# Second attention of a two-layer transformer: scores earlier in a step, and the keys' correction feature from a product with a constant matrix on TensorE

## What was changed

On TensorE the order of a step becomes: transpose of x1, project, the new product, shifts, scores, add_state, mix, transposes of q and k, routing sums, qkv, transpose of x2, gates. The tiles that stages take move accordingly: project, add_state, mix, the transpose of x2, gates and what follows them handle a tile one later in the same step, and the transposes of q and k too. ScalarE's and VectorE's stages are put in the order and at the leads that this needs. The keys' feature 0 was made on VectorE by a head sum, a scaled difference and a product; now `twice_keys` multiplies the transposed keys by the constant matrix 2 I - (ones within a head), which gives 2 k_i - sum in bank 6, and one VectorE product with k finishes it. Since that shares bank 6 with z, mix waits for this product.

```diff
--- before.py
+++ after.py
@@ -41,7 +41,8 @@
 C_PAD = C_TOKEN + TOKENS // P
 JOBS = (ROUTED, ROUTED + SHARED)
 C_OWN = C_PAD + ROWS // P
-NC_COLS = C_OWN + 4
+C_TWICE = C_OWN + 4
+NC_COLS = C_TWICE + 128
 
 
 R_QKV0, R_O0, R_QKV1, R_GATE = 0, 384, 512, 896
@@ -122,7 +123,6 @@
         recs = sb("recs", [P, 3, 2])
         turned = sb("turned", [P, 2, 2 * D])
         scaled = sb("scaled", [P, 2, 2 * D])
-        ksum = sb("ksum", [P, 2, H])
         cyclic = sb("cyclic", [P, 2, H, DH + NDIFF - 1])
         keysT = sb("keysT", [P, P])
         queriesT = sb("queriesT", [P, 4, P])
@@ -170,7 +170,7 @@
                      "a0_num a0_y a0_t3 a0_yT a0_o a0_ln2 a0_t4 a0_x2T a0_gate a0_dmax "
                      "a0_p a0_mask a0_pre a0_idx a0_scat0 a0_scat1 "
                      "a1_mv a1_std a1_ln1 a1_t1 a1_xT a1_qkv a1_qv a1_hsum a1_hstd a1_rope a1_high a1_plain "
-                     "a1_qT a1_ph a1_feat a1_prod a1_qk a1_sqr a1_mask a1_z "
+                     "a1_qT a1_ph a1_feat a1_km a1_prod a1_qk a1_sqr a1_mask a1_z "
                      "a1_zT a1_st a1_state a1_o a1_x1 a1_var2 a1_ln2 a1_t4 a1_x2T a1_gate a1_gcopy "
                      "a1_p a1_mask2 a1_sums a1_scopy a1_idx2 "
                      "a1_scat0 a1_scat1 a1_scat2 a1_scat3 a1_scat4 a1_scat5 a1_scat6 a1_scat7 "
@@ -501,7 +501,7 @@
                         sp.dma_start(xs[1][at(X1_SHARED + SEQ * i + P * t, P), 1:D + 1], xn2[:, slot(i, t), 1:D + 1])\
                             .then_inc(s(f"a1_nat{t % 4}"), 16)
                     stage(8, load_got)
-                    stage(-3, store)
+                    stage(-2, store)
                 stream(i, step)
             each_body(body)
 
@@ -608,7 +608,7 @@
                             g.indirect_dma_start(xs[1], bass.IndirectOffsetOnAxis(idx[:, slot(i, t), c:c + 1], 0),
                                                  xn2[:, slot(i, t), 0:XW], None).then_inc(s(f"a1_scat{t}"), 16)
 
-                    stage(0, causal)
+                    stage(1, causal)
                     stage(-2 * T, scatter_tile)
                 stream(i, step)
             each_body(body)
@@ -700,7 +700,7 @@
 
                         if not isinstance(i, int) or 0 <= T * i + r + 7 < TOKENS // P + 9:
                             need(a, s("a1_mv"), i, r + 8)
-                            need(a, s("a1_var2"), i, r - 1)
+                            need(a, s("a1_var2"), i, r)
                             a.activation(stds[:, (r + 1) % 2, :], moments[:, (r + 1) % 2, :, 1], ACT.Sqrt,
                                          bias=eps1[:, :]).then_inc(s("a1_std"), 1)
 
@@ -759,17 +759,17 @@
                         copy(keysT[:, :], banks[3][:, P:2 * P])
                         a.activation(feats[t % 4][:, 0, :], banks[3][:, 0:P], ACT.Square).then_inc(s("a1_qT"), 1)
 
-                    stage(0, squares)
+                    stage(5, copy_x1)
                     stage(4, root_heads)
-                    stage(1, copy_q)
-                    stage(5, copy_x1)
-                    stage(-4, copy_x2)
-                    stage(-1, copy_z)
                     stage(2, high)
+                    stage(1, features)
+                    stage(1, squares)
+                    stage(0, copy_z)
+                    stage(2, copy_q)
                     stage(5, copy_qkv)
-                    stage(-8, copy_sums)
-                    stage(1, features)
-                    stage(-4, copy_logits)
+                    stage(-7, copy_sums)
+                    stage(-3, copy_x2)
+                    stage(-3, copy_logits)
                     roots()
 
                 def copy_x2(i, t):
@@ -1145,9 +1145,6 @@
                         v.tensor_tensor(qk[:, t, :], scaled[:, t % 2, :], turned[:, t % 2, :], ALU.add)\
                             .then_inc(s("a1_rope"), 1)
 
-                    def sum_k(i, t):
-                        v.tensor_reduce(ksum[:, t % 2, :], heads_of(qk[:, t, D:2 * D]), AX.X, ALU.add)
-
                     def products(i, t):
 
                         need(v, s("a1_high"), i, t + 1)
@@ -1157,16 +1154,12 @@
                         windows = bass.AP(window.tensor, window.offset, steps)
                         v.tensor_tensor(prods[t % 4][:, 1:NDIFF, :].rearrange("p d (h j) -> p d h j", j=DH),
                                         heads_of(qk[:, t, D:2 * D]).unsqueeze(1).broadcast_to([P, NDIFF - 1, H, DH]),
-                                        windows, ALU.mult).then_inc(s("a1_prod"), 1)
-
-                    def product0a(i, t):
-                        v.scalar_tensor_tensor(heads_of(prods[t % 4][:, 0, :]), heads_of(qk[:, t, D:2 * D]), 2.0,
-                                               ksum[:, t % 2, :].unsqueeze(2).broadcast_to([P, H, DH]),
-                                               ALU.mult, ALU.subtract)
-
-                    def product0b(i, t):
-                        p0 = prods[t % 4][:, 0, :]
-                        v.tensor_tensor(p0, p0, qk[:, t, D:2 * D], ALU.mult)
+                                        windows, ALU.mult)
+
+                    def product0(i, t):
+                        need(v, s("a1_km"), i, t + 1)
+                        v.tensor_tensor(prods[t % 4][:, 0, :], banks[6][:, 3 * P:4 * P], qk[:, t, D:2 * D], ALU.mult)\
+                            .then_inc(s("a1_prod"), 1)
 
                     def new_state(i, t):
 
@@ -1187,29 +1180,27 @@
                         v.bn_stats(bn2[:, t % 2, :], row(i, t))
 
                     def moments2(i, t):
-                        v.bn_aggr(moments[:, (t + 1) % 2, 1, :], bn2[:, t % 2, :]).then_inc(s("a1_var2"), 1)
+                        v.bn_aggr(moments[:, t % 2, 1, :], bn2[:, t % 2, :]).then_inc(s("a1_var2"), 1)
 
 
                     stage(3, newton_heads(2))
-                    stage(2, sum_k)
                     stage(4, sum_squares)
                     inverse()
                     routes(stage, 0)
-                    stage(-2, add_attention)
+                    stage(1, product0)
+                    stage(-1, add_attention)
                     stage(7, add_expert(0))
                     v.drain()
                     stage(7, add_expert(1))
                     newton_both(0)
                     routes(stage, 1)
-                    stage(-2, stats2)
-                    stage(2, product0a)
+                    stage(-1, stats2)
                     stage(3, scale_heads)
                     v.drain()
                     stage(7, stats1)
                     newton_both(1)
                     routes(stage, 2)
-                    stage(-2, moments2)
-                    stage(2, product0b)
+                    stage(-1, moments2)
                     stage(4, inverse_heads)
                     stage(3, turn)
                     v.drain()
@@ -1221,9 +1212,9 @@
                     v.drain()
                     routes(stage, 4)
                     stage(4, newton_heads(1))
-                    stage(-1, new_state)
+                    stage(0, new_state)
                     stage(6, normalise1)
-                    stage(-3, normalise2)
+                    stage(-2, normalise2)
                     stage(2, products)
                     v.drain()
 
@@ -1231,7 +1222,7 @@
 
                     wait_earlier(v, s(f"a1_nat{t % 4}"), 16 * (2 * i + t // 4))
                     wait_earlier(v, s(f"a1_scat{t}"), 32 * (i - 1))
-                    v.tensor_scalar(xn2[:, slot(i, t), 1:D + 1], flat(X[:, at(T * i + t, 1), :]), moments[:, (t + 1) % 2, 1, 0:1],
+                    v.tensor_scalar(xn2[:, slot(i, t), 1:D + 1], flat(X[:, at(T * i + t, 1), :]), moments[:, t % 2, 1, 0:1],
                                     recs[:, 0, 1:2],
                                     ALU.subtract, ALU.mult).then_inc(s("a1_ln2"), 1)
 
@@ -1289,7 +1280,7 @@
 
                 def routes(stage, n):
 
-                    for first, lead in ((0, -5), (5, -6), (10, -7), (15, -9)):
+                    for first, lead in ((0, -4), (5, -5), (10, -6), (15, -8)):
                         stage(lead, route(first + n))
 
                 stream(i, step)
@@ -1516,6 +1507,7 @@
                     def mix(i, t):
 
                         need(pe, s("a1_x1"), i, t)
+                        need(pe, s("a1_prod"), i, t + 2)
                         need(pe, s("a1_mask"), i, t + 1)
                         need(pe, s("a1_feat"), i, t + 1)
                         if t > 0:
@@ -1546,10 +1538,19 @@
                                                  start=(t == 0 and d == 0), stop=True, skip_group_check=True)
                         last.then_inc(s("a1_st"), 1)
 
+                    def twice_keys(i, t):
+
+                        need(pe, s("a1_qT"), i, t + 1)
+                        need(pe, s("a1_prod"), i, t)
+                        need(pe, s("a1_zT"), i, t - 1)
+                        need(pe, s("a1_gcopy"), i, t - 4)
+                        pe.matmul(banks[6][:, 3 * P:4 * P], keysT[:, :], K[:, C_TWICE:C_TWICE + P],
```

(26 more changed lines are left out.)

## The program it belongs to

```python
# layer 1 attention; 16 heads of 8
q, k = rope(rmsnorm(split(x @ Wq.T + bq))), rope(rmsnorm(split(x @ Wk.T + bk)))
v = split(x @ Wv.T + bv)
scores = einsum('bqhd,bkhd->bhqk', q, k)
pattern = square(scores / 8) * tril(ones(S, S))
z = einsum('bhqk,bkhd->bqhd', pattern, v)
x1 = x + z @ Wo.T
# layer 1 mixture: router on layernorm(x1), top 2 of 8 experts, plus the shared expert
```

## The kernel as it stood

| | before |
|---|---|
| median of 3 runs | 1668.37 us (1651.3 to 1669.62) |
| profiled execution, its own time | 1663.98 us |
| its span in the trace | 1662.2 us |
| mean granted clock of TensorE | 0.916 |
| busy in 800 to 900 us (second attention): PE / DVE / ACT / POOL | 83.28 / 84.77 / 67.42 / 42.97 us |
| granted clock in that stretch | 0.95 |

### Its profile

How to read it: one execution, slowest core, us unless ns; L and a number is a source line. 1 busy time by engine, 2 the same in 40 slices (tenths; PEclk the granted TensorE clock), 3 DMA queues, 4 the chain that set the end, 5 groups by cost and what they waited for, 6 DMA issues and landing times.

```text
span 1662.2 us, 40836 instructions
## 1 busy us (share of the span) xinstructions
PE 1360.0 (82%) x13792; PEld 1071.7 (64%) x13792; DVE 1020.1 (61%) x3824; ACT 734.2 (44%) x2207; POOL 707.0 (43%) x760
## 2 busy tenths in 40 slices
PE   4887885199999568888888887887858899999997
PEld 1555554188888435555555555555548899999997
DVE  5788786155555488788888878888642222222268
ACT  1222221022222256666667667667524344444443
POOL 1034546466666412223444434444462256555500
PEclk9898895599999769899999999999879899999999
DMA  4001111355556300011111111111036677777776
GB/s 136 1 27 32 39 35 42 106 152 162 163 159 164 84 7 17 22 24 32 37 37 36 37 31 42 35 37 29 22 122 181 185 218 232 219 222 225 216 199 174
DMA packets 151528, 163.63 MB, mean 98 GB/s; under 512 B 20019, under 2 KB 122299, under 8 KB 151378
## 3 DMA queue, kind: packets, MB, share of 16 engines
q1 hardware_dynamic: 133970, 127.79, 28.3%
q0 software_dynamic: 17408, 33.87, 5.9%
HBM read 116.96 MB, written 46.70 MB: 98 GB/s over the span
## 4 chain that ended last, share of the span: by engine, by line
PE 31%; issue 25%; POOL 17%; DVE 10%; ACT 9%; POOLq 4%; DVEq 3%; DMA 1%; SPq 0%
POOL ys L585 10%; ACT score L724 7%; PE bank L1312 6%; PE bank L1531 4%; PE bank L1525 4%; PE bank L1511 4%; PE bank L1561 3%; POOLq L199 3%; POOL xs L608 2%; POOL xs L573 2%; PE bank L1311 2%; PE bank L1306 1%; POOL word L202 1%; PE bank L1543 1%; DVE X L1060 1%
## 5 line engine op out<-in xcount | busy, mean ns | idle before, releaser
L1349 PE MATMUL bank<-XC,WT 128*128 128x256 f32 x1408 | 343.9, 388 | 13.8 <-DVE XC L1012 13.8
L585 POOL DMA_INDIRECT ys<-YT,spot x288 | 285.3, 990 | 91.8 <-issue 91.8
L600 POOL TENSOR_SCALAR_AFFINE_SELECT score<-score 128x2048 f32<-128x2048 f32 x64 | 139.8, 2184 | 379.8 <-ACT score L724 379.8
L1349 PEld LDWEIGHTS bank<-XC,WT 128*128 128x128 f32 x1408 | 258.8, 194 | 49.5 <-DVE XC L1012 20.3
L639 ACT ACTIVATE HT<-bank,WT 128x256 f32<-128x256 f32 x416 | 174.4, 470 | 236.1 <-PE bank L1349 233.4
L980 DVE TENSOR_TENSOR YT<-bank,BT 128x256 f32<-128x256 f32 x176 | 74.5, 423 | 301.2 <-DMA ys<-YT,spot 176.6
L1360 PEld LDWEIGHTS bank<-WT,HT 128*128 128x128 f32 x1664 | 202.5, 192 | 5.4
L573 POOL DMA_INDIRECT xs<-xn,idx x128 | 123.4, 964 | 188.6 <-DVE idx L360 150.0
L1360 PE MATMUL bank<-WT,HT 128*128 128x128 f32 x1664 | 202.8, 276 | 0.0
L637 ACT ACTIVATE SG<-bank,WT 128x256 f32<-128x256 f32 x144 | 60.4, 471 | 209.6 <-PE bank L1349 209.6
L608 POOL DMA_INDIRECT xs<-xn,idx x128 | 126.4, 988 | 47.2 <-issue 30.9
(11 more groups left out here) (222 smaller groups left out, 2647.6 us busy)
## 6 DMA issues: line engine op xcount, KB each, us to landing
WT<-w_exp SPq DMA_DIRECT2D x88, 514.5 KB, 3.8
XT<-xs SPq DMA_DIRECT2D x144, 130.0 KB, 2.8
WT<-w_exp SPq DMA_DIRECT2D x72, 258.5 KB, 2.8
got<-ys SPq DMA_DIRECT2D x64, 128.0 KB, 2.8
BT<-b_out SPq DMA_DIRECT2D x89, 64.0 KB, 4.0
ys<-YT,spot POOLq DMA_INDIRECT x288
X<-x_in SPq DMA_DIRECT2D x8, 512.0 KB, 4.2
xs<-xn,idx POOLq DMA_INDIRECT x256, 2.4
```

What stands on the lines that cost most here:

```text
L585: g.indirect_dma_start(ys[n], bass.IndirectOffsetOnAxis(spot[m][:, a_:a_ + 1], 0), YT[u][:, a_, :], None, bounds_check=2 * TOKENS - 1, oob ...
L600: g.affine_select(out=all_scores, in_=all_scores, compare_op=ALU.is_ge, fill=0.0, base=0, pattern=[[0, H], [1, P]], channel_multiplier=-1)\
L1349: last = pe.matmul(hp[:, c, :], WT[m][:, P * cc:P * (cc + 1)], XC[u], start=True, stop=True)
```

## On the chip

Slower: a run takes 3.1% more time than it did.

| | before | the change |
|---|---|---|
| median | 1668.99 us | 1716.19 us (1706.67 to 1728.93) |
| ratio to before | | 1.031 (1.025 to 1.037) |
| profiled execution, its own time / span | 1663.98 / 1662.2 us | 1706.67 / 1704.6 us |
| squares instructions begun in 700 to 1100 us, four a step | 164, so 41 steps, 9.8 us each | 148, so 37 steps, 10.8 us each |
| transposes of x1 in the same 400 us | 41 (9.8 us) | 38 (10.5 us) |

A forecast was written before the change was run, and what follows sets the result against it. TensorE was taken to set the second attention's step of 9.7 us, its gap included. Some 0.3 us a step over 64 steps gives 19 us, with 0.05 us a step for the clock 23 of 1668 us: 1645 us, range 1612 to 1672.

The forecast's parts named there:

- Squares off TensorE's chain: Second attention: the score squares on ScalarE, 2.07 us, leave TensorE's chain and run beside add_state and mix, 2.24 us.
- A new wait of about 1.4 us ahead of gates: TensorE, end of its step: copies of queries, qkv and x2, 2.8 us, against 1.2 us of qkv work.
- two handovers of about 0.1 us: Two more handovers in TensorE's step, about 0.1 us, named beside the new gap of about 1.5 us.
- The gain of 0.3 us a step: Second attention: TensorE's gap shrinks, so the step loses some 0.3 us; 64 steps give 19 us.
- a product of about 0.1 us: TensorE in each step of the second attention: it gains one new product of about 0.1 us.
- The step in question: TensorE's clock in the second attention: some 0.05 us a step may come back from fewer lower-clock stretches.
- The rival named: Mask on GpSimd holds up VectorE, normalisations 1 us late each step: 1708 us; slower by over 2% had chance 0.05.

The follow-up runs named there:

- the filled kernels: The change with two, or with five, unread 128-column products between the transpose of x2 and gates on TensorE: 1637.60 us with two, 1644.97 us with five.

## Afterwards

### Why the prediction was wrong

The forecast was 1645 us, in a range of 1612 to 1672 us, with a chance of 0.05 for slower by over 2%; measured were 1716.19 us.

**The main cause.** In the change TensorE waits 1.36 us a step, ahead of gates (the router's products for x2), for the copy of x2, which stands behind those of the keys, the queries and qkv in ScalarE's order, and behind that wait its clock falls to 1.2 GHz in three steps of four (28 of 39), where before it was one in three (13 of 43). Granted over 700 to 1100 us were 0.86 instead of 0.95. Two unread products put into the wait, with every dependency kept, brought the clock to 1.00 and the time from 1716.19 to 1637.60 us: the low clock costs 79 us. The kernel before lost some 34 us to it (11% of the time at the low level, half of that lost, 0.54 us in each of 64 steps), and the difference of 45 us is nearly the 47 us by which the change is slower.

**Squares off TensorE's chain: right.** The forecast had the 2.07 us of score squares on ScalarE pass beside add_state and mix. The idle time ahead of the transpose of x1, 67.0 us in 400 us, went to 0.0.

**A new wait of about 1.4 us ahead of gates, from the copies of the queries, of qkv and of x2: right in place and size, though not by its own sum.** Measured were 51.7 us over 38 steps, 1.36 us. The forecast's terms were copies of 1.6 + 0.85 + 0.3 us against 1.2 us of qkv, 1.55 us, and two handovers of about 0.1 us on top. They make 1.6 us or more and hardly a gain over the 1.67 us that it had before (2.07 less 0.4 us); the 1.4 us was set without a reason. That it fitted is luck.

**The gain of 0.3 us a step: not there; at an even clock the new order is no faster.** With the clock held by two filling products a step took 400 / 43 = 9.3 us. Before it was 9.8 us, 0.5 us of it lost in low stretches, and the 28 steps of before in which the clock did not fall, from shifts to shifts, average 9.2 us. The terms say why: the idle time shrank by 1.63 - 1.36 = 0.27 us, but TensorE then waits 5.0 us over 38 steps, 0.13 us each, for the logits' copy ahead of project, and the new product takes 0.2 us at full clock. The forecast named two more handovers of about 0.1 us and a product of about 0.1 us, and left both out of its sum. That the filled kernels took 1637.60 and 1644.97 us, close to the 1645 us forecast, is then no proof of the forecast: they gained by the clock, not by the shorter wait.

**The clock: here it failed.** The step in question said that 0.05 us a step may come back from fewer stretches at the lower clock. It gave no reason; all that it foresaw in this direction was a shorter wait, of about 1.4 us. In fact time at the low level went from 11% to 27.5%, 1.1 to 2.9 us a step. If half of it were lost, that would be 0.9 us a step or 58 us over 64 steps, with the other sign than forecast. It is an upper bound, as not every instruction takes twice as long there: the 8-column products of gates went from 267 to 284 ns in the mean, the shifts' matmuls from 286 to 377. The steps themselves give less: 9.7 us before against 9.2 us in its steps without a fall, 10.4 us in the change against 9.3 us with two filling products, means from one shifts to the next. So the clock took 0.5 us a step before and 1.1 us after. The 0.6 us more make some 40 us, and the 0.1 us by which the new order is slower at full clock make the rest of the 47 us. The shorter wait was not the more harmless one, and its new surroundings were left out of the forecast. Before, the wait was closed by four transposes, add_state and mix. Now it is closed by gates, products of 8 columns, then one transpose, then a short wait for the logits' copy. What makes the change's 1.36 us worse than the 1.63 us before isn't settled: with a remaining wait of 0.92 us the granted clock was 1.00 throughout 700 to 1100 us, and with two more products behind the whole wait it fell less (0.91) and the time was still 1707.13 us. So both the wait's length and what follows it count, the length more. The Trainium skill, "TensorE: Matmul & The Clock Gate", section "HAM oscillation — how this bites in real kernels", describes a loop in which each pause throttles the engine and the work behind it starts at half rate, every turn anew, at a cost of half the throttled time. The trace agrees on the loop, with shifts of 377 ns behind the wait and 275 ns once it was filled, but not on every turn (28 of 39); and the pauses in the page's example are longer than the 1.36 us here.

**The rival named, VectorE held up by the mask on GpSimd and normalisations late: not what happened,** though its 1708 us came near. The hold-up moved from an operation on two columns (1588 to 144 ns; the 190 ns that the forecast gave its twin belong to one on 32 columns, the twin took 137 ns) to the normalisations (1000 ns for x1's, 339 before), but TensorE was at no time found waiting for VectorE ahead of the transpose of x1, 0.0 us.

**The new product: a bystander.** Without it, with the keys' feature 0 on VectorE as before, the new order took 1708.36 us, 1.0245 of before, against 1.031 with it; the intervals overlap. VectorE's busy time fell from 336.63 / 41 = 8.2 to 282.66 / 38 = 7.4 us a step, which bought nothing, as it wasn't the limit.

**What the order could give.** With the transpose and copy of x2 ahead of those of the queries, and the logits' copy ahead of the qkv copies, the change's work took 1581.52 us, 0.945 (0.940 to 0.951) of before: gates no longer wait, the clock is 0.97 to 1.00, and a step takes 400 / 47 = 8.5 us. Whether the kernel before would have gained as much by such an order of its own was not tested.

### What to carry to other kernels

When a change moves TensorE's wait, price the work behind the new place at both clock levels, and look at the granted clock in stretches of one or two microseconds across a step; in this kernel a mean of 0.95 hid a fall in one step of three, and a new order made it three of four. Test it cheaply: put unread products into the wait; a kernel that gets faster by doing more, with its dependencies kept, is held up by the clock. Here the better cure was to put the copies that gates and project need ahead of the others, so that the wait went.

### What the runs showed of the hardware

In the change the granted clock fell behind waits of 1.36 us, three times in four, in a loop that is otherwise busy (TensorE 84 to 85% busy in each stretch of 100 us), and in 4 of 28 falls it stayed low for some 6 us of nearly unbroken work, in the others for about half as long. With waits of 0.92 us it was 1.00 throughout. That isn't a bound: in the kernel of 1581.52 us, where no wait of TensorE was over 1.1 us, it was 0.97 or 0.98 in three of four stretches of 100 us. That more work makes a kernel 4.6% faster (1716.19 to 1637.60 us) wasn't expected.

VectorE's hold-up by GpSimd's causal mask moved with the mask to other operations. In the timeline of the change a normalisation that elsewhere takes 0.33 us lasts as long as the mask:

```profile
839.81 0.33 DVE L1225 TENSOR_SCALAR xn<-X,moments,recs 128x128 f32<-128x128 f32 x1
...
847.88 2.12 DVE L1225 TENSOR_SCALAR xn<-X,moments,recs 128x128 f32<-128x128 f32 x1
847.92 2.00 POOL L600 TENSOR_SCALAR_AFFINE_SELECT score<-score 128x2048 f32<-128x2048 f32 x1 [5.92 <-ACT score L724]
```

It ends at 850.00 us, the mask at 849.92. Not every operation is held up. One step later the update of the state, which reads a bank and the constants, takes its usual 0.33 us in the middle of a mask, and the normalisation behind it ends 0.08 us after that mask:

```profile
859.63 2.00 POOL L600 TENSOR_SCALAR_AFFINE_SELECT score<-score 128x2048 f32<-128x2048 f32 x1 [6.93 <-ACT score L724]
860.39 0.33 DVE L1169 TENSOR_TENSOR state<-bank,K 128x160 f32<-128x160 f32 x1 [2.43 <-PE bank L1523]
860.63 1.08 DVE L1114 TENSOR_SCALAR xn<-X,moments,recs 128x128 f32<-128x128 f32 x1
```

The Trainium skill, "SBUF — State Buffer", section "Who interferes with whom", says that the two engines share a pair of ports, and that where a VectorE operation needs both its pairs, whoever issues first holds the shared one for a whole instruction while the other is blocked. The trace agrees on the blocking, since both normalisations ended 0.08 us after a mask. It doesn't show that the first one holds the ports: in the first rows the normalisation begins 0.04 us ahead of the mask and is held up all the same.
